# First attention: a ring of seven single PSUM banks in place of three slots of two banks

### What does this kernel compute?

```python
q, k, v = ((x @ W + b).reshape(b, s, 16, 8) for ...)
scores = einsum('bihd,bjhd->bhij', q, k) * dh ** -0.5 * lam[None, :, None, None]
attn = softmax(scores, axis=-1)
out = einsum('bhij,bjhd->bihd', attn, v)
normed = (out - mean) * rsqrt(var + EPS) * gn_w + gn_b     # mean and var over rows and width of a head
x = layernorm(x + normed @ Wo + bo)
```

### What was edited?

The ring is a list, made ahead, of all that takes a bank in the first 114 steps: two banks of maxima, two of scores, one for a shift and two for each of the first two turned outputs. The n-th entry gets bank (1, 0, 6, 5, 4, 3, 2)[n % 7] and waits for the reader of the entry seven before. The exponential of a step is two instructions of one bank each in these steps. Where the two banks of maxima are 0 and 6, the reduction is two instructions. The last 14 steps keep three slots of two banks. Outputs of units 0 to 13 gather in bank 7, of unit 14 in bank 6, and of unit 15 in bank 7. The last pairs are turned in three parts (units 13, 14, 15) instead of two. The shift's transpose stands ahead of the scores, at the fourth step of a unit instead of after those of the fifth; GpSimd's normalisation comes one unit later.

```diff
+HELPED = 7
+HEAD = 2 * HELPED
 M_AHEAD = 14
-HELPED = 7
+TAIL = STEPS - M_AHEAD
 SHIFT_0 = 11
 STACK_3_AFTER, COPY_LAST = 6, 3
 V_AFTER = {2: (0,), 4: (1,), 7: (2,), 8: (3,), 11: (4,), 12: (5,), 13: (6, 7)}
 WARM_UP, GN_WARM, LN_WARM = 8, 5, 6
 LN_BANK = 3
-STACK_WARM, START_WARM = (2, 5, 1, 5), 6
+STACK_WARM, START_WARM = (2, 8, 1, 5), 6
 STEP_WARM = 2
 E_RING = 9
 M_RING = 3
 SLOTS = 3
-RAW_AT, SHIFT_AT, O_TURN_AT, O_COPY_AT, INVERT_AT = 2, 4, 5, 6, 8
+RAW_AT, SHIFT_AT, O_TURN_AT, INVERT_AT = 2, 3, 5, 10
 V_LAG = 3
 LAST_UNIT = STEPS - TILES
...
+LAST_TURN = LAST_UNIT - TILES + 3
...
-OUT_BANK = [6] * 6 + [7] * 6 + [6, 7, 6, 7]
-OUT_HALF = [u % 2 for u in range(12)] + [0, 0, 1, 1]
-OUT_START = (0, 6, 12, 13, 14, 15)
-SHIFT_BANK = [6] + [13 - OUT_BANK[u - 1] for u in range(1, UNITS)]
+OUT_BANK = [7] * 14 + [6, 7]
+OUT_HALF = [u % 2 for u in range(14)] + [0, 0]
+OUT_START = (0, 6, 12, 14, 15)
 SHIFT_COLS = 256
-TURNS = (5, 11, 14, 15)
-TURN_BANK_OF = (6, 7, 6, 7)
+TURNS = (5, 11, 13, 14, 15)
+O_TURN_2_AT, O_TURN_3_AT = STEPS - 11, STEPS - 3
+RING_BANKS = (1, 0, 6, 5, 4, 3, 2)
+TAIL_BANK = (2, 0, 4)
+RING = []
+for _i in range(TAIL):
+    RING += [("max", _i + M_AHEAD, 0), ("max", _i + M_AHEAD, 1)]
+    _u, _kt = divmod(_i, TILES)
+    if _u + 2 < UNITS and _kt == SHIFT_AT:
+        RING.append(("shift", _u + 1, 0))
+    if _u - 1 in TURNS[0:2] and _kt in (O_TURN_AT, O_TURN_AT + 1):
+        RING.append(("turn", TURNS.index(_u - 1), _kt - O_TURN_AT))
+    RING += [("s", _i, 0), ("s", _i, 1)]
+RING_AT = {x: n for n, x in enumerate(RING)}
...
+def ring_bank(kind, n, part=0):
+    return RING_BANKS[RING_AT[kind, n, part] % len(RING_BANKS)]
+def shift_bank(u):
+    return 6 if u in (0, UNITS - 1) else ring_bank("shift", u)
...
-        def slot(item):
-            at = SLOT_BANK[item % SLOTS]
-            return ps[:, at:at + 2, :]
-
-        def slot_free(pe, item):
-
-            before = item - SLOTS
-            if before < 0:
-                return
-            if before < 2 * HELPED and before % 2 == 0:
-                pe.wait_ge(z["m_over"], before + 2)
-            elif before < 2 * HELPED:
-                pe.wait_ge(z["m_helped"], before + 1)
-            elif before in M_ITEM:
-                pe.wait_ge(z["m_read"], M_ITEM.index(before) - 2 * HELPED + 1)
-            else:
-                pe.wait_ge(z["e_done"], S_ITEM.index(before) + 1)
+        def m_slot(b):
+            if b < HEAD:
+                at = SLOT_BANK[b % SLOTS]
+                return ps[:, at:at + 2, :]
+            return ps[:, ring_bank("max", b, 1):ring_bank("max", b, 0) + 1, :]
+        def m_bank(b, a):
+            if b < HEAD:
+                return m_slot(b)[:, a, :]
+            one, other = ring_bank("max", b, 0), ring_bank("max", b, 1)
+            return ps[:, max(one, other) if (a == 1) == (one > other) else min(one, other), :]
+        def m_free(pe, b):
+            if b >= HEAD:
+                ring_free(pe, "max", b, 2)
+            elif b >= SLOTS and (b - SLOTS) % 2 == 0:
+                pe.wait_ge(z["m_over"], b - SLOTS + 2)
+            elif b >= SLOTS:
+                pe.wait_ge(z["m_helped"], b - SLOTS + 1)
+        def released(at):
+            if at < 0:
+                return {0: ("m_helped", HEAD - 2), 1: ("m_helped", HEAD - 2), 2: ("m_helped", HEAD), 3: ("m_helped", HEAD),
+                        4: ("m_over", HEAD), 5: ("m_over", HEAD), 6: ("shiftT_sb", 1)}[RING_BANKS[at]]
+            kind, n, part = RING[at]
+            return {"max": ("m_read", n - HEAD + 1), "s": ("e_done", 2 * n + part + 1), "shift": ("shiftT_sb", n + 1),
+                    "turn": ("o_read", 2 * n + part + 1)}[kind]
+        def ring_free(pe, kind, n, parts=1, part=0):
+            at = RING_AT[kind, n, part] - len(RING_BANKS)
+            first, last = released(at), released(at + parts - 1)
+            if first[0] != last[0]:
+                pe.wait_ge(z[first[0]], first[1])
+            pe.wait_ge(z[last[0]], last[1])
+        def bank_free(pe, bank):
+            name, count = released(max(n for n in range(len(RING)) if RING_BANKS[n % len(RING_BANKS)] == bank))
+            pe.wait_ge(z[name], count)
...
-                if u - 1 in TURNS[0:2]:
-                    normalise(u - 1)
+                if u - 2 in TURNS[0:2]:
+                    normalise(u - 2)
...
             for i in range(STEPS):
+                u, kt = divmod(i, TILES)
+                if u - 1 in TURNS[0:2] and kt == RAW_AT:
+                    raw(u - 1)
+                if u + 2 < UNITS and kt == SHIFT_AT:
+                    shift_out(u + 1)
+                if u - 1 in TURNS[0:2] and kt in (O_TURN_AT, O_TURN_AT + 1):
+                    o_copy(u - 1, kt - O_TURN_AT)
                 act.wait_ge(z["s_ready"], i + 1)
                 if i >= E_RING:
                     act.wait_ge(z["pv_done"], i - E_RING + 1)
-                nc.scalar.activation(e_ring[:, i % E_RING], slot(S_ITEM[i]), ACT.Exp).then_inc(z["e_done"], 1)
-                for step, u in extras.get(i, ()):
-                    step(u)
+                if i < TAIL:
+                    for a in range(2):
+                        nc.scalar.activation(e_ring[:, i % E_RING, a, :], ps[:, ring_bank("s", i, a), :], ACT.Exp).then_inc(z["e_done"], 1)
+                else:
+                    nc.scalar.activation(e_ring[:, i % E_RING], ps[:, TAIL_BANK[(i - TAIL) % 3]:TAIL_BANK[(i - TAIL) % 3] + 2, :], ACT.Exp).then_inc(z["e_done"], 2)
...
-                v.tensor_reduce(neg_parts[:].rearrange("p r t c a -> p (r t c) a")[:, at, :], slot(M_ITEM[b]), AX.X, ALU.max,
-                                negate=True).then_inc(z["m_read"], 1)
+                to = neg_parts[:].rearrange("p r t c a -> p (r t c) a")[:, at, :]
+                if ring_bank("max", b, 0) > ring_bank("max", b, 1):
+                    v.tensor_reduce(to, m_slot(b), AX.X, ALU.max, negate=True).then_inc(z["m_read"], 1)
+                else:
+                    v.tensor_reduce(to[:, 1:2], ps[:, 0, :], AX.X, ALU.max, negate=True)
+                    v.tensor_reduce(to[:, 0:1], ps[:, 6, :], AX.X, ALU.max, negate=True).then_inc(z["m_read"], 1)
...
 def raw(u):
+                n, columns = TURNS.index(u), 512 if u == UNITS - 3 else 256
+                v.wait_ge(z["pv_done"], TILES * (u + 1))
+                v.wait_ge(z["oT_ps"], min(2 * n, n + 3))
+                v.tensor_copy(o_raw[:, 0:columns], ps[:, OUT_BANK[u], 0:columns]).then_inc(z["o_raw_done"], 1)
+            def normalise(u):
                 n = TURNS.index(u)
-                v.wait_ge(z["pv_done"], TILES * (u + 1))
-                v.wait_ge(z["oT_ps"], n)
-                v.tensor_copy(o_raw[:], ps[:, TURN_BANK_OF[n], :]).then_inc(z["o_raw_done"], 1)
-
-            def normalise(u):
-
-                n, qc = TURNS.index(u), u % 2
-                v.wait_ge(z["oT_ps"], n + 1)
-                v.wait_ge(z["o_all"], 6)
-                turned = ps[:, TURN_BANK_OF[n], :].rearrange("p (x c) -> p x c", c=32)
-                v.reciprocal(o_inv[:, :, 0:1], turned[:, :, DH:DH + 1]).then_inc(z["o_last"], 1)
-                v.wait_ge(z["o_last"], 3 * (n - 2) + 1)
-                for r in range(2):
-                    x = slice(8 * r, 8 * r + 8)
-                    v.tensor_tensor(o_all[:, 4 * qc:4 * qc + 4, 6 + r, :, :], turned[:, x, 0:DH].rearrange("p (t a) c -> p t a c", a=2),
-                                    o_inv[:, x, 0:1].rearrange("p (t a) c -> p t a c", a=2).broadcast_to([P, 4, 2, DH]), ALU.mult).then_inc(z["o_last"], 1)
-
-            for u in late:
-                invert(u)
+                pair, first, tiles = (6, 0, TILES) if u == UNITS - 3 else (7, 4 * (u % 2), 4)
+                v.wait_ge(z["oT_ps"], n + 4)
+                if n == 2:
+                    v.wait_ge(z["o_all"], 6)
+                turned = ps[:, OUT_BANK[u], 0:64 * tiles].rearrange("p (x c) -> p x c", c=32)
+                v.reciprocal(o_inv[:, 0:2 * tiles, 0:1], turned[:, :, DH:DH + 1]).then_inc(z["o_last"], 1)
+                v.wait_ge(z["o_last"], 2 * (n - 2) + 1)
+                v.tensor_tensor(o_all[:, first:first + tiles, pair, :, :], turned[:, :, 0:DH].rearrange("p (t a) c -> p t a c", a=2),
+                                o_inv[:, 0:2 * tiles, 0:1].rearrange("p (t a) c -> p t a c", a=2).broadcast_to([P, tiles, 2, DH]), ALU.mult).then_inc(z["o_last"], 1)
+            raw(UNITS - 3)
+            normalise(UNITS - 3)
...
-                item = S_ITEM[i]
-                slot_free(pe, item)
+                if i < TAIL:
+                    ring_free(pe, "s", i, 2)
+                elif i < TAIL + 3:
+                    for a in range(2):
+                        bank_free(pe, TAIL_BANK[i - TAIL] + a)
+                else:
+                    pe.wait_ge(z["e_done"], 2 * (i - 2))
                 for a in range(2):
                     rows = slice(HALF_ARRAY * a, HALF_ARRAY * a + HEAD_ROWS + 2)
```

(125 more changed lines are left out.)

2 lines of the change are left out of this document (removed).

### What did one profiled run look like?

The page is one execution under the profiler, slowest core; times in us unless marked ns, Lnnn a source line. Parts: engine busy times, 40 slices in busy tenths (PEclk is TensorE's granted clock), DMA queues, the critical chain, the costliest instruction groups (busy, mean ns, idle before and its releaser), DMA issues.

```text
span 291.5 us, 6260 instructions; the slowest of 8 cores (287.6 to 291.5 us)
## 1 busy us (share of the span) xinstructions
PE 273.9 (94%) x2321; PEld 125.0 (43%) x2321; DVE 231.2 (79%) x467; ACT 202.9 (70%) x348; POOL 75.3 (26%) x128
## 2 busy tenths in 40 slices
PE   7999899999999989999999999988977999999992
PEld 2334222322222323223223232455546476899991
DVE  0758799999989889999998970358799854989772
ACT  2767688888888878888888899512488953865420
POOL 8040000000030082133200700015477631522100
PEclk9999999999999999999999999999979999999998
DMA  6463223442773000000000000003600000076400
GB/s 154 152 200 134 81 59 118 111 124 77 201 188 92 1 6 0 3 1 3 3 1 3 0 3 5 0 0 81 230 0 3 0 3 0 7 233 236 146 0 18
DMA packets 19945, 19.48 MB, mean 67 GB/s; under 512 B 2936, under 2 KB 16904, under 8 KB 19912
## 3 DMA queue, kind: packets, MB, share of 16 engines
q1 hardware_dynamic: 18796, 18.43, 21.3%
q10 hardware_dynamic: 1120, 0.66, 0.9%
HBM read 15.70 MB, written 3.31 MB: 65 GB/s over the span
## 4 chain that ended last, share of the span: by engine, by line
PE 72%; issue 9%; DVE 7%; DMA 4%; ACT 4%; POOL 3%; SPq 1%; POOLq 0%; DVEq 0%; ACTq 0%
PE ps L719 23%; PE ps L699 13%; PE ps L681 11%; PE ps_w L1275 3%; PE ps_w L1259 2%; PE ps L647 2%; PE ps L639 2%; PE ps_w L1241 2%; PE ps_e L1693 2%; DMA w_attn<-in_w_attn 1%; ACT probs L1058 1%; PE ps_w L1289 1%; DMA q_stack<-qk_rows 1%; PE ps_e L1676 1%; PE ps_e L1680 1%
## 5 line engine op out<-in xcount | busy, mean ns | idle before, releaser
L422 ACT ACTIVATE e_ring<-ps 128x1024 f32<-128x1024 f32 x128 | 129.7, 1027 | 23.5 <-PE ps L699 19.7
L526 DVE TENSOR_REDUCE neg_parts<-ps 128x2 f32<-128x1024 f32 x114 | 135.3, 1219 | 7.3 <-PE ps L681 4.9
L719 PE MATMUL ps<-e_ring,v_stage 128*32 128x256 f32 x1024 | 81.4, 391 | 0.0
L681 PE MATMUL ps<-k_stack,q_stack 48*128 48x512 bf16 x256 | 49.0, 383 | 1.8 <-DMA q_stack<-qk_rows 1.0
L699 PE MATMUL ps<-q_stack,k_stack 50*128 50x512 bf16 x256 | 49.5, 386 | 0.7 <-DMA q_stack<-shiftT 0.7
L699 PEld LDWEIGHTS ps<-q_stack,k_stack 50*128 50x128 bf16 x256 | 12.2, 92 | 52.1 <-issue 29.7
L719 PEld LDWEIGHTS ps<-e_ring,v_stage 128*32 128x32 f32 x1024 | 20.3, 108 | 31.2 <-issue 28.7
L281 POOL CAST shift<-neg_top 128x8 bf16<-128x8 f32 x15 | 2.8, 189 | 99.7 <-DVE neg_top L492 86.5
L681 PEld LDWEIGHTS ps<-k_stack,q_stack 48*128 48x128 bf16 x256 | 12.4, 93 | 24.4 <-ACT e_ring L422 13.0
L1527 ACT ACTIVATE silu<-ps_e 128x256 f32<-128x256 f32 x32 | 12.3, 385 | 14.6 <-PE ps_e L1680 14.5
L1058 ACT ACTIVATE probs<-probs,bias 128x256 f32<-128x256 f32 x32 | 15.9, 500 | 3.5 <-DVE bias L1133 3.4
(11 more groups left out here) (226 smaller groups left out, 373.4 us busy)
## 6 DMA issues: line engine op xcount, KB each, us to landing
w_raw<-in_L_ffn_W_up SPq DMA_DIRECT2D x6, 512.0 KB, 7.5
share_all<-share_rows SPq DMA_DIRECT2D x6, 512.0 KB, 4.8
w_down<-in_L_ffn_W_down SPq DMA_DIRECT2D x4, 512.0 KB, 5.8
qk_rows<-parts SPq DMA_DIRECT2D x4, 384.0 KB, 3.1
k_stack<-qk_rows SPq DMA_DIRECT2D x14, 96.0 KB
q_stack<-qk_rows SPq DMA_DIRECT2D x14, 96.0 KB
qk_rows<-parts SPq DMA_DIRECT2D x4, 256.0 KB, 3.3
parts<-in_L_ffn_W_up SPq DMA_DIRECT2D x4, 256.0 KB, 5.8
```

The lines of the kernel that those rows point to most:

```text
L422: nc.scalar.activation(e_ring[:, i % E_RING], slot(S_ITEM[i]), ACT.Exp).then_inc(z["e_done"], 1)
L526: v.tensor_reduce(neg_parts[:].rearrange("p r t c a -> p (r t c) a")[:, at, :], slot(M_ITEM[b]), AX.X, ALU.max, negate=True).then_inc(z["m ...
L681: m = mm(slot(item)[:, a, :], q_stack[rows, pair, q0:q0 + P], k_stack[rows, pair, 512 * c:512 * c + 512], start=True, stop=not less)
L719: m = mm(ps[row:row + 32, bank, at:at + 256].rearrange("p (t q) -> p t q", t=2), v_stage[:, kt, 2 * V_ORDER.index(pair) + a, :], e, start= ...
```

### What were the times without the change?

| what | value |
|---|---|
| device time, median of 3 | 295.11 us (293.54 to 296.64) |
| profiled execution | time 293.27 us, span of the slowest core 291.5 us |
| spans of the 8 cores | 287.6 to 291.5 us |
| TensorE, matmul | 273.9 us busy (94% of the span) |
| VectorE | 231.2 us (79%) |
| ScalarE | 202.9 us (70%) |
| GpSimd | 75.3 us (26%) |
| chain that ended last | TensorE 72%, issue 9%, VectorE 7%, DMA 4%, ScalarE 4%, GpSimd 3% |
| from 60 to 80 us | TensorE 19.55, VectorE 19.56, ScalarE 17.09 us busy |
| from 160 to 180 us | TensorE 19.94, VectorE 13.49, ScalarE 18.16 us busy |
| mean granted TensorE clock | 0.989 to 0.996 of full |

### What happened to the run time?

New time over old: 0.988, so faster.

The changed kernel took 290.28 us (median of 17 runs, 287.95 to 293.31), the kernel before 293.73 us on the same chips; ratio 0.988, 95% interval 0.9853 to 0.9906. The forecast was 296.4 us. The profiled execution took 289.38 us, with spans of 284.7 to 287.5 us.

The account below looks back on a forecast made before the run. The prediction took VectorE to pace the first attention. From 295.1 us it took 2.5 for idle and 0.7 for the last chain, added 2.4 for split reductions and 2.1 for the shift's wait: 296.4 us, range 291.0 to 301.0.

Parts of the forecast that it names:

- VectorE paces the work, 1.21 us a reduction: First attention: VectorE sets the pace, eight reductions back to back in 9.70 us; ScalarE has 0.27 us idle in two steps.
- 2.5 of 7.3 us of idle go: VectorE's idle before the 114 reductions: single banks and normalisation behind the shift remove 2.5 of 7.3 us.
- The last chain is 0.7 us shorter: Last chain: 256-column copy for 512, two transposes for four, one multiplication for two; about 0.7 us less.
- Two halves just fit: ScalarE, each step: two exponentials for one carry about 1.11 to 1.21 us, just fitting under 1.21.
- 16 split reductions at 0.15 us, 2.4 us: VectorE's path: pairs straddling banks 0 and 6 split about 16 reductions in two, 0.15 us each, adding 2.4 us.
- The shift's wait costs 0.15 us in 14 units, 2.1 us: Shift's transpose, one step earlier ahead of the scores, needs GpSimd's result: 0.15 us on each of 14 units, 2.1 us.
- The other side named in the prediction: First attention: single banks' slack hides the shift's wait, 6.5 us of idle goes, only split reductions cost; 290.3 us.

### Why was the prediction wrong?

The forecast was 296.4 us, slightly slower; measured were 290.28 against 293.73, ratio 0.988. The main cause of the gain is that the maxima may start when one bank of the exponential two steps back is free, and not both. That breaks a loop over two steps: exponential, maxima, values, scores, exponential, 2.40 us. In undisturbed steps the reductions now follow each other 1131 ns apart instead of 1200 on average. Making the maxima of the changed kernel wait for both halves again brought two steps to 2.554 us and the time to 302.6 us; putting the exponential of two banks back into one instruction brought 299.6 us. Of the miss of 6.1 us, 1.4 us lie in the starting point: the forecast began from 295.1 us, the median of three executions, and seventeen gave 293.73.

- **"VectorE paces the work, 1.21 us a reduction": the step that failed.** It was read from eight reductions in 9.70 us, shown as one run without idle. They were not at their pace. Their starts alternated 1141 and 1260 ns, the longer one set by the loop; the records of neighbours overlap by about 0.08 us, so a gap of 0.05 us at every second one was all there was to see. The prediction had the period of the loop before it, 2.13 us of exponentials and 0.27 us of idle in two steps, and took the second for slack of ScalarE. The Trainium skill, "VectorE: DVE Perf Modes", section "The TRN2 errata — SBUF-src ops pay a fixed extra latency per instruction", has 120 cycles plus one an element at 0.96 GHz for a source in PSUM; an estimate by that page is 1.19 us for 1024 elements. The trace differs: the starts of such reductions are 1.131 us apart. The sum had no term for a faster step. It was worth 0.51 us in a quiet unit, eight steps in which no output is turned (9.73 us before, 9.22 with the shift's transpose put back where it was), net of split reductions. From the first of the 114 reductions to the last the kernel with the transpose put back takes 136.8 us where the kernel before takes 142.8.
- **"2.5 of 7.3 us of idle go".** The idle before reductions is still 6.0 us (4.7 and 1.3), so 1.3 went. The four units in and behind which an output bank is turned got 1.5 us shorter together. The cause that the prediction named, GpSimd's normalisation moved behind the shift, fits one interval of 2.09 us that became 1.49; the rest of the 1.5 us has no run of its own. In the changed kernel the order matters far more: with the normalisation back ahead of the shift the 114 reductions of one core took 144.1 us instead of 139.7. Of these 4.4 us 1.4 came behind TensorE's stall, in and next to a stretch in which its granted clock was 0.50.
- **"The last chain is 0.7 us shorter".** 0.59 us (6.84 to 6.25), and the stretch between, the last 14 steps, took 0.23 us more.
- **"Two halves just fit".** Right. Two take 1.11 us back to back, the lower end of the 1.11 to 1.21 us that were given; no row stood behind that lower end, as two of the quoted 605 ns make 1.21. The Trainium skill, "VectorE: DVE Perf Modes", has in the same section 172 cycles plus one an element at 1.2 GHz for ScalarE from PSUM, an estimate of 0.57 us for 512 elements; the trace nearly agrees, with 14 of them in 7.74 us, 0.55 us each. The kernel before with its exponentials split, and nothing else, took 145.5 us for the 114 reductions instead of 142.8, so the split alone is a loss.
- **"16 split reductions at 0.15 us, 2.4 us".** There are 15, and a split one takes 1195 ns where a whole one takes 1131: 0.064 us each, 1.0 us in all. The 684 ns of the copy was close to the recorded 682 ns, but the second half starts 0.6 us after the first.
- **"The shift's wait costs 0.15 us in 14 units, 2.1 us".** The mechanism was right, the size was not: the interval there is 1479 against 1131 ns. With the transpose put back behind the scores of the next step the 114 reductions take 136.8 us instead of 139.6, 2.8 us less. This is a loss inside the change, hidden in its gain.
- **The other side named in the prediction**, where the shift's wait is hidden and nearly all idle goes, gave 290.3 us, which is the measured time. That is luck: 1.3 us of idle went and not 6.5, the shift's wait costs 2.8 us, the splits cost 1.0 us and not 2.4, and the faster step is not in that sum either.

So a quiet unit gained 0.51 us by its pace and gave back 0.33 us at the shift. Eight such units make 1.4 of the 3.2 us that the 114 reductions got shorter (142.8 to 139.6), the four in and behind which an output bank is turned 1.5 us.

### What carries over to other kernels?

A run of instructions shown without idle is no proof that its engine sets the pace: look at the starts of single ones, and follow the order of the engine that feeds them for a loop over two or more steps. When a slot is freed and taken again by the same in-order engine, what counts is how early its first bank comes free; splitting the reader helps only if the writer may start on the part. Once such a loop is broken, each wait in the feeding engine's order that used to be covered counts in full, so place small transposes after their input is surely there and keep helpers' long work behind what the loop needs. A stall of the feeding engine can cost more than its length when the granted clock falls behind it.

### What did the runs show of the hardware?

- Reductions of 128x1024 from PSUM have records of mostly 1214 to 1226 ns but start 1131 ns apart where nothing holds them (1078 ns after the one that follows a reciprocal); two of 128x512 (681 ns each) start 598 ns apart. For exponentials of 512 elements the records are 592 and 597 ns, and the starts 493 and 615 ns apart, step after step.
- A second semaphore wait of TensorE that is already met cost 0.09 us for two waits on a loop (2.40 to 2.49 us in two steps), without a releaser in the profile: it is put down to issue.
- After a stall of TensorE of 2.44 us, in the changed kernel with GpSimd's normalisation ahead of the shift, the granted clock fell from 1.00 to 0.50 (1.2 GHz) from 103.7 to 107.1 us, where the stall had ended at 102.4. With stalls of up to 0.5 us at the same place, in the changed kernel, it stayed at 1.00.
- The Trainium skill, "PSUM — Partial Sum Buffer", section "PSUM bank collisions raise a hardware error ⚠️", has the rule to guard PSUM with semaphores by bank and quadrant. The ring's waits go by bank, and the trace shows what that grain is worth: 1.131 us a step where a wait for both banks gives 1.277 (2.554 us for two). No run here shows a collision.
